# Column-softmax exponentials of a small attention, made head by head on ScalarE out of PSUM

### What is the reference?

```python
att = jnp.einsum('bhif,bhjf->bhij', _rmsnorm(w, g1), _rmsnorm(w, g2)) / sqrt_d
score = jax.nn.softmax(att, axis=-1) + jax.nn.softmax(att, axis=-2)
y = jnp.einsum('bhij,bhjf->bihf', score, _rmsnorm(w, g3))
return y.reshape(B, T, C) @ W
```

### What was edited?

For the second family, VectorE now writes only the negated row maximum into the statistics tile. ScalarE makes each head's exponentials straight out of PSUM, with the negated maximum as its bias, and gives each head's row sums in the same pass (`accum_out`). VectorE's row-sum reduction and its subtraction for this family are gone. Since ScalarE is now the last reader of banks 2 and 3, PE waits for `a0_eb` (all exponentials of the image before) ahead of the next scores in them. The semaphore `a0_max` counts only the first family.

```diff
@@ tensor @@
-                    wait(pe, S["a0_eb_in"], b + 2)
+                    wait(pe, S["a0_eb"], b + 2)
                     scores_ji(b + 2, 1, S["a0_scores"])
@@ scalar @@
                     act.wait_ge(S["a0_eb_in"], b + 2)
-                    fn(eb_of(b + 1), eb_of(b + 1), ACT.Exp).then_inc(S["a0_eb"], 1)
+                    for hh in range(H):
+                        last = fn(eb_of(b + 1)[:, hh, :], ps[0:T, 2 + hh // 4, (hh % 4) * T:(hh % 4 + 1) * T], ACT.Exp,
+                                  bias=sm[:, (b + 1) % 2, 1, hh:hh + 1], accum_out=sm[:, (b + 1) % 2, 2, hh:hh + 1])
+                    last.then_inc(S["a0_eb"], 1)
@@ vector @@
+            def row_max(b, pk, j):
+
+                stat = sm[:, b % 2, j, :].rearrange("p (a h) -> p a h", a=2)
+                return V.tensor_reduce(stat, pair4(pk, T), AX, ALU.max, negate=j == 1)
...
             def inverse_sums(b):
                 if 0 <= b < B:
                     dve.wait_ge(S["a0_eb"], b + 1)
-                    link(V.tensor_reduce(sm[:, b % 2, 2, :], eb_of(b), AX, ALU.add))
                     V.reciprocal(sm[:, b % 2, 3, :], sm[:, b % 2, 2, :]).then_inc(S["a0_inv"], 1)
...
-                    shift(b + 2, 1, 1, eb_of(b + 2), S["a0_eb_in"], lambda: inverse_sums(b + 1))
-                else:
-                    inverse_sums(b + 1)
+                    row_max(b + 2, 1, 1).then_inc(S["a0_eb_in"], 1)
+                inverse_sums(b + 1)
```

More of the change, by code:

```diff
@@ L1357, in _, with shift @@
             V.tensor_scalar(decay[:, 0, :], decay[:, 0, :], 1.0 / HD ** 0.5, None, ALU.mult)
-            def shift(b, pk, j, dst, done, between):
+            def row_max(b, pk, j):
                 stat = sm[:, b % 2, j, :].rearrange("p (a h) -> p a h", a=2)
[L1362 to L1366, removed]
+                return V.tensor_reduce(stat, pair4(pk, T), AX, ALU.max, negate=j == 1)
+            def shift(b):
+                stat = sm[:, b % 2, 0, :].rearrange("p (a h) -> p a h", a=2)
+                row_max(b, 0, 0).then_inc(S["a0_max"], 1)
+                dve.wait_ge(S["a0_max"], b + 1)
+                V.tensor_tensor(ea[:, b % 2].rearrange("p (a h) n -> p a h n", a=2), pair4(0, T),
+                                bc(stat.unsqueeze(3), T, 2, HB, T), ALU.subtract).then_inc(S["a0_ea_in"], 1)
             def inverse_sums(b):
@@ L1393, in _ @@
                     wait(dve, S["a0_eT"], b + 1)
-                    shift(b + 2, 0, 0, ea[:, b % 2], S["a0_ea_in"], lambda: None)
+                    shift(b + 2)
                 if b >= 1:
```

### What did one profiled run look like?

The page is one execution under the profiler, slowest core; times in us unless marked ns, Lnnn a source line. Parts: engine busy times, 40 slices in busy tenths (PEclk is TensorE's granted clock), DMA queues, the critical chain, the costliest instruction groups (busy, mean ns, idle before and its releaser), DMA issues.

```text
span 523.9 us, 9041 instructions
## 1 busy us (share of the span) xinstructions
PE 457.5 (87%) x3079; PEld 384.7 (73%) x3079; DVE 306.7 (59%) x840; ACT 229.1 (44%) x550; POOL 95.9 (18%) x99
## 2 busy tenths in 40 slices
PE   2669999899986989998698998897899998878997
PEld 2348987688986879896486886784689966556876
DVE  2758966667232434576233666783666647556787
ACT  2254423155343545553355555223555555072222
POOL 1100000275000377187000002041100010010000
PEclk9758979799998999999699999699999999899999
DMA  7900005266299999174000551000134110001663
GB/s 263 384 7 1 3 1 202 60 208 209 87 328 339 316 301 280 46 203 113 8 2 1 163 163 40 1 0 1 43 115 142 33 31 1 1 1 43 176 177 94
DMA packets 31914, 60.12 MB, mean 115 GB/s; under 512 B 3976, under 2 KB 10520, under 8 KB 31744
## 3 DMA queue, kind: packets, MB, share of 16 engines
q1 hardware_dynamic: 28912, 51.91, 31.4%
q0 software_dynamic: 2960, 7.66, 4.9%
HBM read 51.23 MB, written 8.33 MB: 114 GB/s over the span
## 4 chain that ended last, share of the span: by engine, by line
PE 63%; DMA 12%; DVE 11%; ACT 5%; issue 4%; POOL 3%; SPq 1%; POOLq 0%; DVEq 0%; ACTq 0%
PE ps L456 60%; DMA sp_x<-xs 6%; POOL sp_g L1910 3%; DMA cst<-in_consts 2%; ACT lnv L974 2%; DMA w_sb<-in_w 1%; DMA sp_w<-in_w,spill_u 1%; DVE xn L1268 1%; ACT rstd L974 1%; PE ps L746 1%; PE ps L536 1%; DVE t L1298 1%; DMA ys<-sp_y 1%; PE ps L511 1%; ACT t L974 1%
## 5 line engine op out<-in xcount | busy, mean ns | idle before, releaser
L456 PE MATMUL ps<-xr,wr 128*128 128x260 f32 x700 | 147.7, 330 | 2.5 <-DVE tb L1615 1.9
L456 PEld LDWEIGHTS ps<-xr,wr 128*128 128x128 f32 x700 | 107.9, 189 | 18.9 <-issue 3.9
L456 PE MATMUL ps<-gb,w_sb 128*128 128x260 f32 x384 | 115.9, 386 | 0.8 <-DVE gb L1619 0.4
L974 ACT ACTIVATE ab<-ps,w_sb 128x260 f32<-128x260 f32 x160 | 75.6, 477 | 57.4 <-PE ps L456 56.9
L1619 DVE TENSOR_TENSOR gb<-ab,cb 128x260 f32<-128x260 f32 x160 | 68.5, 429 | 54.1 <-ACT ab L974 44.5
L456 PEld LDWEIGHTS ps<-gb,w_sb 128*128 128x128 f32 x384 | 58.9, 188 | 5.3 <-DVE gb L1619 5.1
L974 ACT ACTIVATE sp_hT<-ps,sp_w 128x96 f32<-128x96 f32 x138 | 39.5, 337 | 47.0 <-PE ps L456 47.0
L456 PE MATMUL ps<-sp_xT,sp_w 128*128 128x96 f32 x276 | 42.8, 279 | 0.6 <-DVE sp_xT L1633 0.4
L456 PE MATMUL ps<-cst 128*128 128x252 f32 x162 | 42.6, 402 | 0.7 <-DVE t L1788 0.6
L456 PE MATMUL ps<-sp_w,sp_hT 128*96 128x128 f32 x276 | 42.7, 278 | 0.1
L1640 DVE COPY sp_y<-ps 96x128 f32<-96x128 f32 x69 | 19.8, 287 | 38.3 <-PE ps L456 38.3
(11 more groups left out here) (296 smaller groups left out, 661.1 us busy)
## 6 DMA issues: line engine op xcount, KB each, us to landing
sp_w<-in_w SPq DMA_DIRECT2D x24, 514.0 KB, 7.7
cb<-gate_rows SPq DMA_DIRECT2D x40, 260.0 KB, 3.5
w_sb<-in_w SPq DMA_DIRECT2D x24, 257.0 KB, 3.1
w_sb<-in_w SPq DMA_DIRECT2D x8, 514.0 KB, 3.4
xs<-cb SPq DMA_DIRECT2D x1, 3328.0 KB, 18.3
ys<-sp_y SPq DMA_DIRECT2D x17, 192.0 KB, 5.6
sp_x<-xs SPq DMA_DIRECT2D x8, 384.0 KB, 9.3
w_sb<-in_w SPq DMA_DIRECT2D x16, 192.0 KB, 2.4
```

Source lines behind the costliest of these rows:

```text
L456: return nc.tensor.matmul(o, lhsT, rhs, start=start, stop=stop, **kw)
L974: return nc.scalar.activation(o, i, f, **kw)
```

### What were the times without the change?

| what | value |
|---|---|
| median of 3 runs | 527.02 us (526.74 to 533.71) |
| the profiled execution | 525.75 us, span 523.9 us |
| PE busy over the span | 457.5 us, 87% |
| VectorE busy over the span | 306.7 us, 59% |
| ScalarE busy over the span | 229.1 us, 44% |
| GpSimd busy over the span | 95.9 us, 18% |

### Faster or slower?

Run time went up by 1.9%.

| what | before | changed |
|---|---|---|
| median of 4 executions | 527.03 us (526.74 to 533.71) | 541.25 us (531.89 to 547.55) |
| ratio, 95% interval | | 1.0187 [1.0103, 1.0271] |
| the profiled execution | 525.75 us | 537.61 us, span 535.4 us |
| end of the attention-0 loop in the span | 75.3 us | 86.1 us |
| from there to the end of the span | 448.6 us | 449.3 us |

A forecast was written before the change was run, and what follows sets the result against it. PE alone was taken to bound attention-0 at 4.19 us per image; a new 5.3 us loop through ScalarE adds 1.1 us over seven images, +7.7 us, less a few tenths for the lighter start: 534.5 us, range 529 to 541.

The forecast's parts named there:

- TensorE alone set the pace: Attention-0 stage, steady images: the chain of waits is PE alone, 3.72 + 0.47 = 4.19 us per image, at full clock.
- VectorE's lighter load: Attention-0: one subtraction and one row-sum reduction fewer per image, each about 0.69 us, counting only ahead of the first images.
- a loop through ScalarE: Attention-0: PE's next scores wait for the eighth exponential; the period grows by 1.1 us over seven images, +7.7 us.
- The term for the exponentials: ScalarE, second family: eight exponentials with sums take about 0.42 us per head, 3.4 us per image.
- The activation itself: ScalarE: one 65-column exponential with bias lasts 310 ns, about 210 to 230 ns from start to start.
- the sum's hand-out: ScalarE: handing out each head's sum costs a further small operation, up to 200 ns; without it, 1.8 us per image.
- The loop named: Attention-0, per image: scores 1.04, maximum 0.69, exponentials 3.4, three hand-overs of about 0.05, together 5.3 us against 4.19.
- TensorE's full clock for the whole loop: Attention-0 stage: PE's 4.19 us per image was taken at full granted clock; no fall was priced.
- The way named for a time that is not slower: Attention-0: sums cost nothing, eight exponentials take 1.8 us, loop 3.7 us stays under PE's 4.19; 526 us.

### Why was the prediction right in direction and size, and wrong in its sum?

- The main cause of the slowdown is that two PSUM banks stay occupied until the last of the eight exponentials of an image, and TensorE's next scores wait for them. With eight exponentials and eight sums still on ScalarE (2.03 us per image out of SBUF, 2.46 out of PSUM) but the banks released by VectorE's subtraction as before, the kernel took 527.03 us, ratio 1.0000 [0.9943, 1.0058] to the kernel before; as changed it took 541.25 us, ratio 1.0187 [1.0103, 1.0271].
- That TensorE alone set the pace, at 4.19 us per image, and that VectorE's lighter load would bring next to nothing, held: VectorE's busy time fell from 306.7 to 296.8 us and the kernel did not get faster.
- That the change would close a loop through ScalarE was right. The forecast was slower by 7.5 us, 534.5 us with a range of 529 to 541. The ratio stands for 537 us, inside the range, and the median of 541.25 is just above it. The sum reached that place by three errors that partly cancel, so that it came so near was in part luck. The forecast gave 0.75 to a change within 2% and 0.24 to a slower kernel beyond it; the interval, 1% to 2.7%, has 2% inside it, so the runs do not decide between the two.
- The term for the exponentials was too large: 3.4 us per image (0.42 per head) were forecast, 2.46 us (0.29 per head out of PSUM) were measured. The activation itself was sized right: with no sums, eight take 1.73 us, 0.20 from start to start, against an estimate of 0.21 to 0.23. What was too large was the sum's hand-out. Its instruction lasts 0.19 to 0.21 us but adds only 0.09 us (2.46 less 1.73 us, over eight), since it overlaps both neighbours. The Trainium skill, page "VectorE: DVE Perf Modes", section "The TRN2 errata", gives 172 cycles plus the element count at 1.2 GHz for ScalarE out of PSUM. For 65 elements that is an estimate of 198 ns; the trace's spacing of 0.20 us agrees, while one such activation lasts 0.31 us.
- The loop named was not the one that bound most images. With 2.46 us for the exponentials, the forecast's loop (scores, maximum, exponentials) is 4.37 us, which the trace shows at the start of the stage (42.57 to 46.94 us), and would have cost 0.18 us per image. In the steady part a longer loop over two images bound: exponentials done, then on TensorE the next scores, the multiplication of an earlier image's exponentials with its values, and the first-family scores of the image after (3.94 us together), then on VectorE, in its program order, the first family's maximum and subtraction, the normalization, the second family's maximum, then the exponentials. It takes 9.30 us for two images, 4.65 each, 0.46 above TensorE's pace. It is not enough to ask which wait a held buffer makes; the work that stands ahead in order on each engine belongs to the loop too.
- The clock was left out altogether: the forecast took TensorE's full clock for the whole loop. TensorE waited 1.5 and 1.9 us in the two early rounds, and its granted clock then fell from 1.00 to 0.50. The same 52 instructions took 7.28 us where they take 3.93 at full clock, the next two pieces 0.88 and 4.74 us against 0.47 and 3.94: 4.6 us lost there, of the 10.8 us by which the loop's end moved. A second execution stayed at half clock until about 72 us and ended the loop at 90.4 us instead of 86.1. With TensorE kept busy by matmuls of a constant in just those two waits, the clock stayed full from 42 to 74 us and the loop ended at 82.0 us (before: 75.3). Set beside that execution, the loss in the first execution of the changed kernel divides, as an estimate from one execution of each kernel, into 1.3 us up to the third image's second-family scores, 2.0 us of longer loop from there to the last image's, 4.4 us of half clock in the same stretch, and 3.0 us behind it. So the waits alone account for about a third of it. The Trainium skill, page "TensorE: Matmul & The Clock Gate", section "What's actually happening", states that a hardware monitor passes full or half clock by how busy the engine has lately been. At the first fall the trace agrees, with 2.54 us busy of 4 from 41 to 45 us and 0.06 of 1 from 46 to 47 us. At the end of the loop it does not: in the kernel before, TensorE was busy in the whole of every 2 us from 46 to 74 us, and the clock fell at 73 us all the same.
- The way named for a time that is not slower, sums that cost nothing beside the exponentials, was tried with the sums left out of ScalarE's pass: 1.73 us for the eight, 4.28 us per image, ratio 1.0012 [0.9971, 1.0054], no difference that can be measured. The forecast of 1.8 us and of a TensorE-bound loop was right there. The whole fused form therefore fails on 0.7 us per image in a place where there was no slack for it.
- That the held banks alone suffice shows in the kernel before with only the wait moved behind its single 0.64 us exponential: ratio 1.0085 [1.0032, 1.0138], 4.44 us per image.

What stays open is the fall of the clock at the end of the loop. It came in every trace, at 73 us in the kernel before, at 77.5 us in the changed one, and at 69.5 us with the banks released early, and its cause stays open. The stretch from the last image's second-family scores to the loop's end took 8.5 us before, the last 2.3 at half clock, and 11.6 us in the changed kernel, the last 8.6 at half clock. But that stretch took 10.4 us with the banks released early too, in a loop that ended only 0.6 us later than before, so the 3.0 us between the two cannot be put down to the change alone.

### What carries over to other kernels?

When an engine reads PSUM directly instead of a copy in SBUF, count how long the bank is held, not how much work is saved: here 1.3 us less VectorE work per image was worth nothing, and about 1.8 us longer reading of two banks cost 1% to 2.7% of the kernel. Draw the loop through the new wait over as many iterations as the engines run ahead of each other, with all work that stands in order on each. Where the loop makes TensorE idle, look for the granted clock behind the idle stretch, and price the stretch at half clock as a rival of its own.

### What did the hardware show that was not expected?

- Reading out ScalarE's sum: the instruction lasts 0.19 to 0.21 us, but the spacing from start to start of 65-column exponentials out of PSUM with a bias grows only from 0.20 to 0.29 us. From SBUF without a bias, with sums, the spacing is 0.24 us. The timeline of the run with the banks released early shows it:

```profile
52.13 0.24 ACT L974 ACTIVATE vs<-vs 65x65 f32<-65x65 f32 x1
52.27 0.19 ACT L974 ACTIVATION_READ_ACCUMULATOR vs<-vs 65x1 f32 x1
52.37 0.24 ACT L974 ACTIVATE vs<-vs 65x65 f32<-65x65 f32 x1
```

- Two waits of 1.5 and 1.9 us were followed by a fall of the clock in both traces of the changed kernel, while two waits of 2.0 us together, the longest 1.1 in one kernel and 1.4 in another, were not; and the half clock lasted about 10 us in one execution and about 24 in another of the same kernel, while PE was busy throughout.
